# Seven separate sums in the down stage, low parts of its first visit on GpSimd, and earlier loads at the end of attention

## What was changed

In the down stage VectorE adds each product straight from its PSUM bank to one place: P6 and P3 to the right half of the even row tile, P2 to its left half, P5 and P7 to the right half of the odd tile, P4 to its left half. P1 has a sum of its own for each pair (copied by ScalarE in the first visit, added by VectorE in the others), and GpSimd adds that sum to three quarters of the pair's y in the last visit, a step ahead. GpSimd also makes the low parts of runs 2, 3 and 4 of the seven moving operands, which VectorE made before. TensorE waits for the low parts by two counters. In the last visit the statistics of the last rows are divided otherwise. The splits of the first runs come one place earlier and in another order; the loads of y in the first visit stand ahead of those of h. At the end of attention the first two loads of gate and up weights and the first three loads of token blocks stand earlier in SyncE's order, ahead of the stores of the third chunk's rows.

```diff
-            if c == CHUNKS - 1:
-
-                self.dq.all_stored(sp, UNITS_EARLY)
-                gu.load_tokens(sp, 0)
-                for s in range(2):
-                    sp.wait_ge(self.xe_out[s], 32 * TT // 2)
-                gu.load_tokens(sp, 1)
-                gu.load_tokens(sp, 2)
             for t in range(TT):
                 if c:
                     sp.wait_ge(self.x1_out[t], 16 * c)
@@ -666,13 +658,22 @@
             if c == CHUNKS - 2:
                 for n in range(TT):
                     self.xe_load(sp, n, self.xe[n % 2])
+                    if n == TT - 1:
+
+                        sp.wait_ge(self.scores_ready, TT * CHUNKS)
+                        self.dq.all_stored(sp, 2 * KT)
+                        for j in range(2):
+                            gu.load_weights(sp, j)
                     if n:
                         self.xe_store(sp, n - 1, self.xe[(n - 1) % 2])
+
+                self.dq.all_stored(sp, UNITS_EARLY)
+                gu.load_tokens(sp, 0)
                 self.xe_store(sp, TT - 1, self.xe[(TT - 1) % 2])
-                sp.wait_ge(self.scores_ready, TT * CHUNKS)
-                self.dq.all_stored(sp, 2 * KT)
-                for j in range(2):
-                    gu.load_weights(sp, j)
+                for s in range(2):
+                    sp.wait_ge(self.xe_out[s], 32 * TT // 2)
+                gu.load_tokens(sp, 1)
+                gu.load_tokens(sp, 2)
...
-FIRST_SPLIT = {"B11": 298, "T2": 299, "T1": 300, "B21": 301, "T3": 302, "T4": 303, "B22": 304}
+FIRST_SPLIT = {"T1": 297, "B11": 298, "T2": 299, "B21": 300, "T3": 301, "T4": 302, "B22": 303}
...
+ON_POOL = (2, 3, 4)
...
-    def third_lo(self, dve, r, name):
+    def third_lo(self, eng, r, name):
         t, s, runs = self.td[name], r % DEEP, 1 if r else 2
-        dve.wait_ge(self.td_hi_done, splits_until(r, name))
-        dve.tensor_tensor(out=t[:, 1, s:s + runs, :], in0=t.bitcast(F32)[:, 1, s:s + runs, :],
-                          in1=t.bitcast(F32)[:, 0, s:s + runs, :], op=ALU.subtract).then_inc(self.td_lo_done, 1)
+        done = self.td_lo_pool if r in ON_POOL else self.td_lo_done
+        eng.wait_ge(self.td_hi_done, splits_until(r, name))
+        eng.tensor_tensor(out=t[:, 1, s:s + runs, :], in0=t.bitcast(F32)[:, 1, s:s + runs, :],
+                          in1=t.bitcast(F32)[:, 0, s:s + runs, :], op=ALU.subtract).then_inc(done, 1)
 
     def third_split(self, pe, j, name):
 
-        r = window(j).stop - 1
-        pe.wait_ge(self.td_lo_done, splits_until(r if r > 1 else 0, name))
+        for r in window(j):
+            if r == 0 or r > 1:
+                pe.wait_ge(self.td_lo_pool if r in ON_POOL else self.td_lo_done, lows_until(r, name))
...
+            if visit == 0 and j + 2 < TOKEN_PAIRS:
+                self.load_sums(sp, j + 2)
             if j + 2 < PAIRS:
                 self.load_weights(sp, FIRST_PAIR + j + 2)
             operands(j, ("T3",))
-            if visit == 0 and 2 <= tp + 1 < TOKEN_PAIRS:
-                self.load_sums(sp, tp + 1)
...
-        def add(jj, corner):
-
-            j, (visit, tp) = jj - FIRST_PAIR, of_pair(jj)
-            s = jj % 2
-            if visit == 0:
-                self.y_loaded(pool, tp)
-            if corner == "21":
-                pool.wait_ge(self.p1s_done, jj + 1)
-                if visit:
-                    pool.wait_ge(self.c21_done, full(jj - TOKEN_PAIRS))
-                n, y, e = 3 * j, self.y[2 * tp + 1][:, 0:BANK], self.p1s[s]
-            elif corner == "12":
-                pool.wait_ge(self.u2_done, full(jj))
-                if visit:
-                    pool.wait_ge(self.c12_done, jj - TOKEN_PAIRS + 1)
-                n, y, e = 3 * j + 1, self.y[2 * tp][:, BANK:HID], self.u2[s]
-            else:
-                pool.wait_ge(self.u3_done, full(jj))
-                if visit:
-                    pool.wait_ge(self.c22_done, full(jj - TOKEN_PAIRS))
-                n, y, e = 3 * j + 2, self.y[2 * tp + 1][:, BANK:HID], self.u3[s]
-            pool.wait_ge(self.y_sum, n)
-            pool.tensor_tensor(out=y, in0=y, in1=e[:, :], op=ALU.add).then_inc(self.y_sum, 1)
+        def add_p1(jj):
+
+            tp, at = of_pair(jj)[1], jj - TOKEN_PAIRS
+            pool.wait_ge(self.p1_added, (VISITS - 2) * TOKEN_PAIRS + tp + 1)
+            c22, c21 = (self.y[2 * tp + 1][:, bass.ts(h, BANK)] for h in (1, 0))
+            c12, p1 = self.y[2 * tp][:, BANK:HID], self.p1[tp][:, :]
+            pool.wait_ge(self.u3_done, full(at))
+            pool.tensor_tensor(out=c22, in0=c22, in1=p1, op=ALU.add).then_inc(self.y_sum, 1)
+            pool.wait_ge(self.c21_done, full(at))
+            pool.tensor_tensor(out=c21, in0=c21, in1=p1, op=ALU.add).then_inc(self.y_sum, 1)
+            pool.wait_ge(self.u2_done, full(jj))
+            pool.tensor_tensor(out=c12, in0=c12, in1=p1, op=ALU.add).then_inc(self.y_sum, 1)
...
-        add(FIRST_PAIR, "21")
-        add(FIRST_PAIR, "12")
+        first = PAIRS - TOKEN_PAIRS
         for j in range(PAIRS):
             jj = FIRST_PAIR + j
-            visit, tp = of_pair(jj)
             if j + 1 < PAIRS:
                 self.sums_first(pool, jj + 1)
-            add(jj, "22")
+            if j >= first + 2:
+                rstd(2 * (j - 2 - first))
+                rstd(2 * (j - 2 - first) + 1)
             if j + 1 < PAIRS:
                 self.sums_last(pool, jj + 1)
-                add(jj + 1, "21")
-                add(jj + 1, "12")
-            if visit == VISITS - 1 and tp:
-                rstd(2 * tp - 2)
-                rstd(2 * tp - 1)
-        rstd(LAST_ROWS[2])
-        rstd(LAST_ROWS[3])
+                if j + 1 >= first:
+                    add_p1(jj + 1)
+                for at, r, name in SPLITS:
+                    if r in ON_POOL and position("P5", HALVES, j) <= at < position("P5", HALVES, j + 1):
+                        self.third_lo(pool, r, name)
+        for t in LAST_ROWS:
+            rstd(t)
...
-            if name in ("P1", "R1"):
+            if name == "P1" and h == HALVES:
+                if of_pair(jj)[0] == 0:
+                    tp = of_pair(jj)[1]
+
+                    act.wait_ge(self.c12_done, FIRST_PAIR - 2 if tp < 2 else FIRST_PAIR)
+                    act.wait_ge(self.c22_done, full(FIRST_PAIR - 3 if tp < 2 else FIRST_PAIR - 1))
+                    act.wait_ge(self.c21_done, full(FIRST_PAIR - 3 if tp < 2 else FIRST_PAIR - 1))
+                    act.activation(self.p1[tp][:, :], ps[:, bank, :], ACT.Copy).then_inc(self.p1s_done, 1)
...
+        def add_corner(name, jj):
+
+            j, (visit, tp) = jj - FIRST_PAIR, of_pair(jj)
+            at, early, base = jj - TOKEN_PAIRS, jj - FIRST_PAIR < TOKEN_PAIRS, 3 * (jj % 2)
+            k = 3 * tp if visit == VISITS - 1 else 0
+            even, odd = self.y[2 * tp], self.y[2 * tp + 1]
+            bank = base + {"P1": 0, "P2": 0, "P6": 1, "P7": 1, "P4": 1, "P5": 2, "P3": 2}[name]
+            if name == "P1":
+
+                if early:
+                    return
+                y, done = self.p1[tp][:, :], self.p1_added
+                dve.wait_ge(self.p1s_done, FIRST_PAIR + tp + 1)
+                if visit > 1:
+                    dve.wait_ge(done, j - 2 * TOKEN_PAIRS + 1)
+            elif name == "P6":
+                y, done = even[:, BANK:HID], self.u2_done
+                if early:
+                    self.y_loaded(dve, tp)
+                else:
+                    dve.wait_ge(self.c12_done, at + 1)
+            elif name == "P5":
+                y, done = odd[:, BANK:HID], self.c22_done
+                if visit == VISITS - 1:
+                    dve.wait_ge(self.y_sum, k + 1)
+                if not early:
+                    dve.wait_ge(self.u3_done, full(at))
+            elif name == "P2":
+                y, done = even[:, 0:BANK], self.y11_done
+                if not early:
+                    dve.wait_ge(done, j - TOKEN_PAIRS + 1)
+            elif name == "P7":
+                y, done = odd[:, BANK:HID], self.u3_done
+                dve.wait_ge(self.c22_done, full(jj))
+            elif name == "P4":
+                y, done = odd[:, 0:BANK], self.c21_done
+                if visit == VISITS - 1:
+                    dve.wait_ge(self.y_sum, k + 2)
+                if not early:
+                    dve.wait_ge(done, full(at))
+            else:
+                y, done = even[:, BANK:HID], self.c12_done
+                if visit == VISITS - 1:
+                    dve.wait_ge(self.y_sum, k + 3)
+                dve.wait_ge(self.u2_done, full(jj))
+            dve.tensor_tensor(y, ps[:, bank, :], y, ALU.add).then_inc(done, 1)
...
+            if third:
+                add_corner(name, jj)
+            elif name == "P6":
                 dve.wait_ge(self.p1s_done, jj + 1)
-                if third and j3 >= 2:
-                    dve.wait_ge(self.y_sum, 3 * (j3 - 2) + 2)
```

(98 more changed lines are left out.)

## The program it belongs to

```python
x = layernorm(x + attn(x))          # softmax(q k^T / 16) v, then Wo and bo
Wg, Wu, Wd = dequant(gate), dequant(up), dequant(down)
h = silu(x @ Wg) * (x @ Wu)         # 2048 x 2752
x = layernorm(x + h @ Wd)           # 2048 x 1024
```

## Baseline

| | |
|---|---|
| median of three runs | 1779.84 us |
| the profiled execution | 1781.59 us, span 1779.8 us |
| TensorE busy | 1688.0 us (95%) |
| VectorE busy | 1323.6 us (74%) |
| GpSimd busy | 941.8 us (53%) |
| ScalarE busy | 609.6 us (34%) |
| TensorE busy, 900 to 1240 us (gate and up) | 340.0 of 340 us |
| TensorE busy, 1400 to 1600 us (down, middle) | 199.0 of 200 us |
| TensorE busy, 1760 to 1780 us (the end) | 7.5 of 20 us |

### One profiled run, no edit

The page is one execution under the profiler, slowest core; times in us unless marked ns, Lnnn a source line. Parts: engine busy times, 40 slices in busy tenths (PEclk is TensorE's granted clock), DMA queues, the critical chain, the costliest instruction groups (busy, mean ns, idle before and its releaser), DMA issues. The chain is left out here.

```text
span 1779.8 us, 22203 instructions
## 1 busy us (share of the span) xinstructions
PE 1688.0 (95%) x7680; PEld 1381.9 (78%) x7680; DVE 1323.6 (74%) x1734; ACT 609.6 (34%) x1046; POOL 941.8 (53%) x887
## 2 busy tenths in 40 slices
PE   8999999979999999989999999999978899999986
PEld 7888777757888888878888888888856688888764
DVE  7567777856778876645679888888686678878876
ACT  4223233333533233223432332332343333334343
POOL 4232534663455563552256666666354666666665
PEclk9999899999999999999999999999999999999999
DMA  6666463674446554343545465464655233333333
GB/s 217 224 209 224 147 221 127 249 282 175 158 139 202 181 178 152 151 162 137 172 158 197 157 207 192 176 214 166 231 164 173 78 95 113 96 100 113 119 131 130
DMA packets 111888, 298.74 MB, mean 168 GB/s; under 512 B 11509, under 2 KB 35281, under 8 KB 105376
## 3 DMA queue, kind: packets, MB, share of 16 engines
q1 hardware_dynamic: 84816, 198.34, 32.2%
q0 software_dynamic: 26384, 95.57, 15.9%
q10 hardware_dynamic: 576, 3.41, 0.5%
HBM read 202.04 MB, written 95.50 MB: 167 GB/s over the span
## 5 line engine op out<-in xcount | busy, mean ns | idle before, releaser
L1296 DVE TENSOR_TENSOR c_s<-c_sf,c_s 128x512 fp32r<-128x512 f32 (+2 forms) x296 | 243.7, 826 | 146.9 <-ACT c_s L1290 142.4
L1290 ACT ACTIVATE c_s<-c_sf 128x512 fp32r<-128x512 f32 (+2 forms) x296 | 168.6, 570 | 385.3 <-PE ps L92 256.3
L90 PE MATMUL ps<-c_T,c_s 128*128 128x512 f32 x680 | 266.8, 392 | 4.6 <-DVE c_s L1296 4.6
L91 PE MATMUL ps<-c_T,c_s 128*128 128x512 f32 x680 | 265.6, 391 | 0.0
L92 PE MATMUL ps<-c_T,c_s 128*128 128x512 f32 x680 | 265.2, 390 | 0.0
L90 PE MATMUL ps<-c_B,c_s 128*128 128x512 f32 x528 | 207.3, 393 | 0.3 <-DVE c_s L1296 0.3
L92 PE MATMUL ps<-c_B,c_s 128*128 128x512 f32 x528 | 206.4, 391 | 0.0
L91 PE MATMUL ps<-c_B,c_s 128*128 128x512 f32 x528 | 206.4, 391 | 0.0
L1530 POOL TENSOR_TENSOR e_y<-e_y,c_u 128x512 f32<-128x512 f32 x64 | 97.8, 1528 | 139.3 <-DVE c_u L1684 93.7
L90 PE MATMUL ps<-e_T,c_s 128*128 128x512 f32 x352 | 141.3, 401 | 22.1 <-DVE c_s L1296 13.6
L1296 DVE TENSOR_TENSOR c_s<-c_wf,c_s 128x512 fp32r<-128x512 f32 x130 | 119.7, 921 | 56.3 <-ACT c_s L1290 55.2
(11 more groups left out here) (191 smaller groups left out, 3937.2 us busy)
## 6 DMA issues: line engine op xcount, KB each, us to landing
c_wf<-w_in SPq DMA_DIRECT2D x42, 1024.0 KB, 7.0
hs<-c_h SPq DMA_DIRECT2D x88, 256.0 KB, 2.6
w_in<-d_val POOLq DMA_DIRECT2D x48, 448.0 KB, 6.6
c_hf<-hs SPq DMA_DIRECT2D x19, 768.0 KB, 4.8
a_x_f<-xT SPq DMA_DIRECT2D x32, 256.0 KB, 6.6
b_x<-x SPq DMA_DIRECT2D x16, 512.0 KB, 11.6
x_scratch<-b_x SPq DMA_DIRECT2D x16, 512.0 KB, 3.2
c_xs<-xe_scratch SPq DMA_DIRECT2D x8, 1024.0 KB, 7.0
```

The source lines that it names most:

```text
L90: pe.matmul(out, lhs[0], rhs[0], start=first, stop=False, skip_group_check=chained)
L91: pe.matmul(out, lhs[0], rhs[1], start=False, stop=False, skip_group_check=chained)
L1290: act.activation(self.s_hl[b % 4][:, 0, 0:depth(jj), :], src, ACT.Copy).then_inc(self.shi_done, 1)
L1296: dve.tensor_tensor(self.s_hl[b % 4][:, 1, 0:k, :], src, self.s_hl[b % 4][:, 0, 0:k, :].bitcast(F32), ALU.subtract).then_inc(self.slo_done, 1)
```

## A guess before measuring

The prediction took TensorE to bound the kernel and summed 12 (first visit) + 4 (last visit) + 1 (end) + 7 (token load) = 24 us, so 1756 us, between 1744 and 1771 us.

## On the chip

Faster: a run takes 2.5% less time than it did.

The changed kernel takes 1734.55 us (median of four runs, 1734.17 to 1737.6) against 1780.43 us before (median of four runs): a ratio of 0.9748, 95% interval 0.9731 to 0.9765. It is 46 us faster, outside the predicted range on the low side.

A forecast was written before the change was run, and what follows sets the result against it.

The forecast's parts named there:

- the first visit, forecast at 12 us: First visit of the down stage: removing the order between VectorE and GpSimd wins back 12 of TensorE's 18 us idle.
- 18 us, the idle time of two windows of 40 us: First visit of the down stage: TensorE busy only 31.4 and 30.2 of 40 us, so some 18 us idle.
- Low parts on GpSimd relieve VectorE: First down-stage visit: 21 low parts, about 17 us, leave VectorE; GpSimd drops its additions, so its load stays about the same.
- the other way that the prediction named: Down stage: late low parts behind block sums, plus VectorE's extra last-visit addition, stall TensorE: 1788 us; slower by over 0.3%: 0.05.
- the removed order between the engines: Down stage: PSUM banks go to y without an addend, ending TensorE's waits through VectorE on GpSimd; 12 us in first visit.
- The middle visits have nothing to give: Middle visits of the down stage: TensorE is full there, so no gain was counted.
- The end of attention: Token loads issued some 5 us sooner, no longer behind row stores, win back 7 of a transpose's 10.1 us wait.
- The last visit and the end: Last visit of the down stage gives back 4 us; the end saves about 1 us.
- additions of P1 that come a step ahead: Last visit of the down stage: the reason given for 4 us gained despite VectorE's one more addition per step.

## Review

### Why the prediction was wrong

**The direction was right, the size was not.** Forecast was 24 us (1756 us, range 1744 to 1771); measured were 46 us (1734.55 us). The main cause of the measured gain is the first visit of the down stage, 25 of the 47.4 us between the two traces, and within it the place of the loads of y in SyncE's order. With only these loads moved ahead of those of h in the kernel before, the time fell from 1782.5 to 1761.8 us; with only that undone in the changed kernel, the time rose from 1734.6 to 1752.1 us.

**The step that failed: the first visit, forecast at 12 us and measured at 25.** The prediction followed TensorE's waits to VectorE and from there to GpSimd's addition, and stopped. GpSimd itself stood 26.5 us for y's transfer in that visit, with the block sums behind it. The prediction did not look at that wait or at the lines of the diff that move the load; its sum had no term for them. SyncE, which issues the loads in order, came to y only after the wait for h's free slot, where it stood 51.4 us in seven waits. In the changed kernel with y loaded one step ahead as before, but ahead of h, the first visit took 84.0 us, while it took 104.0 us with y behind h. The Trainium skill (DMA: Bandwidth & Descriptors, section "Anatomy of one DMA — SWDGE (gpsimd) path") says that a semaphore wait happens on the sequencer that issues the transfer, before it is dispatched. The two runs agree, on SyncE's queue: 20.0 us of the first visit hang on which side of h's wait the load stands. TensorE was idle for 11.2 us of these; in the other 8.8 us its matmuls took longer, at a granted clock of 0.90 against 1.00.

**The size of the loss was also misread.** The prediction took 18 us, the idle time of two windows of 40 us. Counted by matmuls, the first visit lost 111.0 - 76.7 = 34.3 us (76.7 us is the pace of the middle visits after the change): the windows covered 80 of its 111 us, and idle time, 24.9 us in the whole visit, leaves out that its matmuls kept TensorE busy for 86.1 us instead of 76.7. The granted clock was 0.96 in that visit, against 1.00 in the third.

**"Low parts on GpSimd relieve VectorE" gained nothing that the runs show.** In the changed kernel with only the low parts put back on VectorE, the time was 1730.59 us and the first visit 80.5 us, 5.5 us less than with them on GpSimd. The relief itself was smaller than forecast: VectorE's busy time in the visit was 62.9 us with the low parts on GpSimd and 70.9 us with them back, 8.0 us and not 17. ScalarE waited 20.6 us for GpSimd's block sums with the low parts there and 8.2 us without, which is half of the other way that the prediction named (block sums late behind the low parts). Whether the low parts on GpSimd cost time stays open: the ratios to the kernel before, 0.9715 (0.9695 to 0.9734) without them there and 0.9748 (0.9731 to 0.9765) with them, overlap, and with them on GpSimd and y one step ahead of its use the kernel took 1731.45 us. With y's loads behind h's, the first visit took 104.0 us with the low parts on GpSimd and 106.5 us with them on VectorE, no clear difference.

**That the removed order between the engines helps was right, in another way than told.** With y's loads ahead of h's and every low part on VectorE, replacing the old sums by the separate ones (with the order of the first splits and the loads in attention) took the first visit from 94.5 to 80.5 us; with y's loads behind h's, and the same loads in attention in both, from 109.5 to 106.5. Most of this gain only shows once the wait for y is gone. Part of the small one was lost to the clock: TensorE's idle time fell by 6.5 us, but its granted clock was 0.89 against 0.97, and its matmuls took 3.5 us more. The large gain comes with VectorE's own durations: a low part of a 128x256 block took 0.76 to 0.84 us beside GpSimd's additions and 0.49 us without them, and VectorE's busy time in the visit fell from 90.0 to 70.9 us although it makes six sums for each step of that visit in both. That the two engines hold each other up is read from these durations; no run took the overlap away by itself.

**"The middle visits have nothing to give" missed 3.5 us.** They took 117.0 and 116.5 us before and 115.0 us each after: 0.228 us for each of 504 matmuls, without a pause. They were as short (115.0 and 114.5 us) in the changed kernel with the low parts on VectorE and y's loads behind h's, so neither of those two made the difference.

**The end of attention was undersized.** Forecast were 7 of the 10.1 us that a transpose waited for its tokens; gate and up began 11.2 us earlier. In the kernel before with only this order of loads changed, gate and up began 8.7 us earlier, and the time was 1770.58 us, 12.0 us less. The wait was gone altogether in the changed kernel. In the kernel before, TensorE's granted clock was also lower at that place, 0.84 of full speed between 400 and 420 us (part of that stretch at 1.2 GHz), after TensorE had been busy for 9.7 of the 20 us before; the changed kernel has 1.00 there.

**The last visit and the end came out near their terms:** 6.0 and 1.1 us for 4 and 1 forecast. No run took these parts alone, so the reason given for them, additions of P1 that come a step ahead, is not shown. VectorE has the additional sum there and is busy 113.8 of 126.5 us; TensorE stands idle for 9.2 us, against 12.3 us before, where the prediction took about 10.

### What to carry to other kernels

When a wait list ends with one engine, follow what that engine stood on, through every in-order queue, until a transfer or a full engine stands at the end; an addition that waits for its operand holds up all the work behind it in its engine's order. In an issuing queue, put loads whose place is free ahead of loads that must wait for a slot. Time a stage by counting its matmuls from border to border, since idle time alone shows only part of a loss.

### What the runs showed of the hardware

Part of what GpSimd does in this kernel shows again as longer instructions on VectorE. VectorE's instructions in the kernel before with only y's loads moved ahead of h's, with two operands from SBUF (L1296) and with one from PSUM (L1692, L1696, L1700):

```profile
1308.25 0.99 DVE L1296 TENSOR_TENSOR c_s<-c_hf,c_s 128x256 fp32r<-128x256 f32 x1
1309.17 0.68 DVE L1696 TENSOR_TENSOR e_y<-ps,e_y 128x512 f32<-128x512 f32 x1
1309.77 0.94 DVE L1296 TENSOR_TENSOR c_s<-c_sf,c_s 128x256 fp32r<-128x256 f32 x1
1310.63 0.68 DVE L1700 TENSOR_TENSOR e_y<-ps,e_y 128x512 f32<-128x512 f32 x1
...
1314.20 0.68 DVE L1692 TENSOR_TENSOR e_y<-ps,e_y 128x512 f32<-128x512 f32 x1
1314.80 0.41 DVE L1296 TENSOR_TENSOR c_s<-c_hf,c_s 128x256 fp32r<-128x256 f32 x1
```

GpSimd in the same stretch; after the last of these it was idle for 2.55 us:

```profile
1307.68 1.28 POOL L1530 TENSOR_TENSOR e_y<-e_y,c_p1s 128x512 f32<-128x512 f32 x1
1309.13 1.30 POOL L1530 TENSOR_TENSOR e_y<-e_y,c_u 128x512 f32<-128x512 f32 x1 [0.17 <-POOL e_y L1530]
...
1312.47 0.92 POOL L1314 TENSOR_TENSOR c_sf<-c_hf 128x256 f32<-128x256 f32 x1
```

The subtraction with both operands in SBUF took 0.94 to 0.99 us next to a GpSimd instruction and 0.41 us while GpSimd was idle; the addition that reads PSUM took 0.68 us either way. The Trainium skill (SBUF — State Buffer, section "SBUF: two separate sides") says that VectorE operations with two SBUF inputs and GpSimd operations that read SBUF take a shared port pair by an exclusive lock. The trace agrees, with 0.41 us against 0.94 to 0.99. By that rule VectorE's busy time holds time in which it waited for GpSimd, and the sums taken straight from PSUM, 0.68 us either way, show none of it.
